# Label rows prepared in the first FFN's slot, a copy moved ahead of the signs on ScalarE, and a power moved up on GpSimd

## The diff under test

The loads of the label rows move from slot 8 to the slots before the first FFN. VectorE's ten operations and ScalarE's four on them move from slots 8 and 9 to slot 0, behind chunks 3, 5 and 7. On ScalarE the copy of the turned exponentials (`pt`), and the copies of the counts, stand ahead of the signs of the same chunk. On POOL the sum of `hb` is cut in two halves of two tiles, with the power and shift of `y`'s layernorm between them.

```diff
@@ SyncE
                 sp.dma_start(stage2[:, 0:2 * K, :], wl).then_inc(stage2_in, 16)
+
+            def load_labels():
                 for first in LABEL_ROWS:
                     sp.dma_start(lab_f[first:first + LABELS, :], lab).then_inc(lab_in, 16)
...
                 if j == -2:
                     load_w1(2)
+                    load_labels()
@@ POOL
+                def add_rows(i):
+                    pool.wait_ge(hg_ready, now.done(R, R))
+                    for r in HALVES[i]:
+                        nc.gpsimd.tensor_tensor(hb[now.j % 2][:, r, :], hb[now.j % 2][:, r, :], c1_r[:, now.p, :], ALU.add).then_inc(hb_ready, 1)
+
                 if now.there():
-                    pool.wait_ge(hg_ready, now.done(R, R))
-                    for r in range(R):
-                        nc.gpsimd.tensor_tensor(hb[now.j % 2][:, r, :], hb[now.j % 2][:, r, :], c1_r[:, now.p, :], ALU.add).then_inc(hb_ready, 1)
+                    add_rows(0)
...
                 if v.there():
                     pool.wait_ge(y_var, v.done(2, 2))
                     scale_and_shift(LN_Y, y_rstd, v.done(2, 1))
+                if now.there():
+                    add_rows(1)
@@ ScalarE
                         nc.scalar.activation(act_hi[:, c % RING, :], held[:, :], ACT.Copy, scale=SA).then_inc(act_hi_ready, 1)
+                    if c == 0 and a3.ends() and a3.group() < G - 1:
...
+                        nc.scalar.activation(counts[:, :], ps_counts[v.there()], ACT.Copy, scale=SL).then_inc(counts_ready, 1)
...
+                    if c == 0 and w.there():
+
+                        act.wait_ge(p_turned, w.done(1, 1))
+                        wait(act, mixed, w.done(2))
+                        nc.scalar.activation(pt[:, :, :].rearrange("p r i -> p (r i)"), ps_t[:, :], ACT.Copy).then_inc(pt_ready, 1)
                     for past, unit in enumerate((now, v, a2)):
...
                             nc.scalar.activation(over[:, l, :], adjt_in[:, :], ACT.Sign, bias=thresholds[:, l:l + 1]).then_inc(over_ready, 1)
-                    if c == 0 and a3.ends() and a3.group() < G - 1:
...
-                    if c == 0 and w.there():
...
-                    if c == 2 and j == LAST_MAP_SLOT + 1:
+                    if (j, c) == (0, 5):
                         prepare_labels()
@@ VectorE
                     nc.vector.tensor_tensor(wl_eye[:, :, :], wl_eye[:, :, :], both[:, :, s, :], ALU.add).then_inc(wl_steps, 1)
+
+            def step_labels():
                 dve.wait_ge(lab_in, 16 * 3 * len(LABEL_ROWS))
...
             def prepare_last():
-                dve.wait_ge(lab_stepped, 2 * len(LABEL_ROWS))
                 dve.wait_ge(wl_hi_ready, 1 + len(LABEL_ROWS))
...
+            def prepare_labels():
+                dve.wait_ge(lab_stepped, 2 * len(LABEL_ROWS))
+                dve.wait_ge(wl_hi_ready, len(LABEL_ROWS))
                 for first in LABEL_ROWS[1::2]:
...
                     if c == 4 and j == LAST_MAP_SLOT + 1:
                         prepare_last()
+                    if (j, c) == (0, 3):
+                        step_labels()
+                    if (j, c) == (0, 7):
+                        prepare_labels()
```

More of the change, by code:

```diff
@@ L753, in body @@
                         nc.scalar.activation(act_hi[:, c % RING, :], held[:, :], ACT.Copy, scale=SA).then_inc(act_hi_ready, 1)
[L754 to L762, removed]
                     if c == 0 and a3.ends() and a3.group() < G - 1:
@@ L775, in body @@
                         nc.scalar.activation(pt[:, :, :].rearrange("p r i -> p (r i)"), ps_t[:, :], ACT.Copy).then_inc(pt_ready, 1)
+                    for past, unit in enumerate((now, v, a2)):
+                        if not unit.ends() or unit.group() == G - 1 or (past, c) not in SIGNS[unit.apart()]:
+                            continue
+                        g = unit.group()
+                        act.wait_ge(adjt_loaded, g * 32 + 32)
+                        act.wait_ge(wl_steps, 2)
+                        wait(act, counted, g)
+                        for l in SIGNS[unit.apart()][past, c]:
+                            nc.scalar.activation(over[:, l, :], adjt_in[:, :], ACT.Sign, bias=thresholds[:, l:l + 1]).then_inc(over_ready, 1)
                     if c == 3 and w.there():
```

## The program it belongs to

```python
h = relu(layernorm(x))                              # x: 128 x 64 x 256
for l in range(3):
    si, sj = h @ attn_w[l, :d], h @ attn_w[l, d:]
    scores = leaky(si[:, :, None] + sj[:, None, :] + attn_b[l], 0.2)
    attn = softmax(where(adj + eye > 0, scores, -inf))
    u = layernorm(h + attn @ h) * g1[l] + beta1[l]
    ff = gelu(u @ W1[l] + b1[l]) @ W2[l] + b2[l]    # 256 -> 1024 -> 256
    h = layernorm(u + ff) * g2[l] + beta2[l]
x = x + h
r = relu(layernorm(x))
out = x + (r + sum_dir(r @ weights[dir].T) + bias[adj].sum(axis=2))   # adj picks rows of bias: 16 labels
```

## The kernel as it stood

| | |
|---|---|
| time, median of 3 runs | 1269.07 us (1265.95 to 1269.93) |
| the profiled execution: time, span | 1264.85 us, 1263.0 us |
| mean granted TensorE clock | 0.983 |
| PE busy | 1217.7 us (96%) |
| DVE busy | 1076.8 us (85%) |
| ACT busy | 1035.7 us (82%) |
| POOL busy | 861.8 us (68%) |

### Its profile

How to read it: one execution, slowest core, us unless ns; L and a number is a source line. 1 busy time by engine, 2 the same in 40 slices (tenths; PEclk the granted TensorE clock), 3 DMA queues, 4 the chain that set the end, 5 groups by cost and what they waited for, 6 DMA issues and landing times.

```text
span 1263.0 us, 25573 instructions
## 1 busy us (share of the span) xinstructions
PE 1217.7 (96%) x8704; PEld 810.5 (64%) x8704; DVE 1076.8 (85%) x3300; ACT 1035.7 (82%) x1684; POOL 861.8 (68%) x1149
## 2 busy tenths in 40 slices
PE   7899999989999999999999999999999999999996
PEld 5566666656666666666666666666666666666664
DVE  7888888888988989888988988898898979778775
ACT  4678887879888897988889888888988888787884
POOL 3457766766667766777687767768676776766782
PEclk7899999989999999999999999999999999999998
DMA  9222221302223323041322404132231311121133
GB/s 300 56 51 34 43 51 35 88 18 59 62 57 76 60 46 89 18 101 35 76 51 35 93 18 97 38 76 62 49 93 18 75 35 35 35 59 18 51 58 86
DMA packets 183538, 76.91 MB, mean 61 GB/s; under 512 B 152944, under 2 KB 179696, under 8 KB 183408
## 3 DMA queue, kind: packets, MB, share of 16 engines
q1 hardware_dynamic: 183408, 75.28, 27.6%
HBM read 33.84 MB, written 8.39 MB: 33 GB/s over the span
## 4 chain that ended last, share of the span: by engine, by line
PE 60%; ACT 20%; DVE 9%; issue 7%; POOL 4%; DMA 1%; SPq 0%; ACTq 0%; DVEq 0%; POOLq 0%
PE ps_f L1156 25%; PE ps_h L1143 24%; ACT ps_h L749 4%; ACT y L798 3%; DVE dots_junk L932 3%; PE ps_a L1210 3%; PE ps_a L1275 3%; ACT L749 3%; ACT L793 2%; DVE act_lo L900 2%; ACT act_hi L753 2%; ACT stage L813 2%; ACT stage L762 1%; POOL rstd L592 1%; PE ps_t L1248 1%
## 5 line engine op out<-in xcount | busy, mean ns | idle before, releaser
L1143 PE MATMUL ps_h<-ht,w_hi 128*128 128x512 f16 x1536 | 459.7, 381 | 17.7 <-DVE act_lo L900 8.4
L1156 PE MATMUL ps_f<-w_hi,act_hi 128*128 128x256 f16 x1536 | 419.8, 273 | 0.7 <-DVE y L955 0.6
L1156 PE MATMUL ps_f<-w_hi,act_lo 128*128 128x256 f16 x1536 | 419.3, 273 | 0.0
L1156 PE MATMUL ps_f<-w_lo,act_hi 128*128 128x256 f16 x1536 | 419.2, 273 | 0.0
L749 ACT ACTIVATE ps_h<-ps_h,b_f 128x512 f32<-128x512 f32 x384 | 251.5, 655 | 134.8 <-PE ps_h L1143 132.9
L900 DVE SCALAR_TENSOR_TENSOR act_lo<-ps_h,act_hi 128x512 f16<-128x512 f32 x384 | 258.5, 684 | 108.6 <-ACT act_hi L753 107.7
L592 POOL TENSOR_TENSOR rstd<-var,half 128x4 f32<-128x4 f32 x128 | 162.6, 1271 | 146.0 <-DVE neg_mean L915 139.5
L753 ACT ACTIVATE act_hi<-ps_h 128x512 f16<-128x512 f32 x384 | 229.3, 597 | 12.2
L1143 PEld LDWEIGHTS ps_h<-ht,w_hi 128*128 128x128 f16 x1536 | 148.3, 98 | 132.0 <-DVE act_lo L900 14.4
L1143 PE MATMUL ps_h<-ht,w_lo 128*128 128x512 f16 x768 | 229.8, 381 | 0.0
L1156 PEld LDWEIGHTS ps_f<-w_hi,act_hi 128*128 128x128 f16 x1536 | 150.3, 98 | 72.4 <-issue 22.2
(11 more groups left out here) (127 smaller groups left out, 1836.7 us busy)
## 6 DMA issues: line engine op xcount, KB each, us to landing
x_in<-in_x SPq DMA_DIRECT2D x16, 512.0 KB, 5.0
out<-stage SPq DMA_DIRECT2D x64, 128.0 KB, 2.4
stage<-in_x_moved SPq DMA_DIRECT2D x14, 512.0 KB, 4.9
stage<-in_w SPq DMA_DIRECT2D x6, 1024.0 KB, 9.1
adjt_in<-in_adj_t SPq DMA_DIRECT2D x30, 128.0 KB, 3.2
adj_in<-in_adj SPq DMA_DIRECT2D x16, 128.0 KB, 2.6
adj_in<-in_adj_moved SPq DMA_DIRECT2D x16, 128.0 KB, 3.0
attn_r<-in_attn_w SPq DMA_DIRECT2D x1, 768.0 KB, 5.6
```

The costliest lines, as they stand in the source:

```text
L1143: mm = nc.tensor.matmul(ps_h[(v.j * C + c) % HELD][:, :], a[:, v.p, k, c * P:(c + 1) * P], ht[v.j % 2][:, b, :, k, :], start=(k == 0 and n ...
L1156: mm = nc.tensor.matmul(ps_f[r // 2][:, r % 2, :], a[:, c % RING, r * P:(r + 1) * P], b[:, v.p, c, :], start=(c == 0 and r % 2 == 0 and n ...
```

## Measured

The edit saved 1.1% of the run time.

The changed kernel took 1254.39 us, the median of 4 runs (1253.68 to 1255.33), beside 1269.5 us for the kernel before (4 runs, 1265.95 to 1270.05). The ratio is 0.9887 with a 95% interval of 0.9867 to 0.9907: 15.1 us faster by the medians, 12 to 17 us by the interval. The forecast was 1261.6 us with a range of 1256.0 to 1267.0: the sign was right, and the gain was about twice what was forecast. Beside 25 runs of the kernel before that were taken with the first four experiments (median 1267.69 us) it would be 13.3 us.

What follows compares the result with a forecast made beforehand. TensorE, busy for 96% of the span, was taken to bound the kernel. The terms -7.3 (slot 9) + 2.3 (slot 0) - 2.0 (copies) - 0.5 (power) gave -7.5 us: 1261.6 us, range 1256.0 to 1267.0.

Steps and rivals of the forecast that it cites:

- the power of y's layernorm, moved up on POOL: Each slot: ScalarE normalises y about 1.5 us sooner, mostly where TensorE does not wait for it; 0.5 us gained.
- TensorE's waits between 300 and 1150 us: Between 300 and 1150 us TensorE idles for only some 8 us.
- The label rows' stop in slot 9: Slot 9: TensorE waits 4.18 us for a low half behind VectorE's label work; all expected back.
- the low clock behind it: Slot 9, after the stop: granted clock 0.50, then 0.72, for 4 us each; 3.1 us, all expected back.
- The price in slot 0: Slot 0: label work moved there makes TensorE wait about 1.5 us, other work adds about 0.8; costs 2.3 us.
- The clock held behind that stop: Slot 0: the stops are short, so the clock was expected to hold.
- The copies ahead of the signs: TensorE's waits for the copy of the turned exponentials: 2 us back of the 5.3 us after 52 us.
- The strongest other side: Slot 0: late low halves stop TensorE 4 us and lower its clock; first transposes delayed; about 1274 us; slower chance 0.05.

Runs made afterwards that it cites:

- the first four experiments: Changed kernel with POOL's old order, 1263.49 us; kernel before with only POOL's new order, 1256.71, only ScalarE's new order, 1263.95, or only the label rows in slot 0, 1265.7.

## Review

### Why the forecast was wrong

**The main cause: the power of y's layernorm, moved up on POOL between the two halves of hb's sum.** With only that put into the kernel before, it took 1256.7 us instead of 1267.7, 11.0 us less; with only that taken out of the changed kernel, it took 1263.5 us instead of 1254.4, 9.1 us more. The forecast allowed it 0.5 us, since ScalarE would normalise y sooner, but "mostly where TensorE does not wait for it". This is the step that failed.

The power did stand on TensorE's path, in slots 2 to 8 (a slot is the time in which TensorE works through the eight chunks, 0 to 7, of one unit's FFN). These lines of slot 4 in the trace of the kernel before show the chain; others between them are left out:

```profile
150.93 0.15 DVE L915 TENSOR_SCALAR neg_mean<-mv 128x4 f32<-128x4 f32 x1
...
151.60 1.21 DVE L985 SCALAR_TENSOR_TENSOR h_lo<-h,h_hi 128x1024 f16<-128x1024 f32 x1
151.63 2.15 POOL L592 TENSOR_TENSOR rstd<-var,half 128x4 f32<-128x4 f32 x1
152.62 0.51 ACT L793 ACTIVATE exps<-shifted,ln_sp 128x256 f32<-128x256 f32 x1
153.85 0.20 POOL L594 TENSOR_TENSOR shift<-neg_mean,rstd 128x4 f32<-128x4 f32 x1
154.09 1.09 ACT L798 ACTIVATE y<-y,shift,rstd 128x256 f32<-128x256 f32 x2 [0.96 <-POOL shift L594]
155.20 1.28 ACT L749 ACT_TABLE_LOAD   x1
156.50 0.66 ACT L749 ACTIVATE ps_h<-ps_h,b_f 128x512 f32<-128x512 f32 x1
157.19 0.60 ACT L753 ACTIVATE act_hi<-ps_h 128x512 f16<-128x512 f32 x1
157.82 0.69 DVE L900 SCALAR_TENSOR_TENSOR act_lo<-ps_h,act_hi 128x512 f16<-128x512 f32 x1 [1.11 <-ACT act_hi L753]
158.62 0.59 PE L1143 MATMUL ps_h<-ht,w_hi 128*128 128x512 f16 x2 [1.20 <-issue]
```

ScalarE waits 0.96 us for POOL's shift. Behind it in ScalarE's list stand a table load, chunk 5's gelu and its high half, and then VectorE's low half, each starting as soon as the one before is done. The first product of the next slot waits for that low half, since the hidden buffers are three deep: 1.20 us, which the view calls "issue" as it names no releaser. The matmul starts 0.1 us after the low half's end (157.82 + 0.69 = 158.51). The stop of 1.2 us was read as nobody's, and it began with POOL. The same stretch of the changed kernel:

```profile
151.07 1.02 POOL L595 TENSOR_TENSOR rstd<-var,half 128x4 f32<-128x4 f32 x1 [0.81 <-DVE neg_mean L929]
151.50 1.21 DVE L999 SCALAR_TENSOR_TENSOR h_lo<-h,h_hi 128x1024 f16<-128x1024 f32 x1
152.17 0.61 POOL L597 TENSOR_TENSOR shift<-neg_mean,rstd 128x4 f32<-128x4 f32 x1
153.46 1.08 ACT L806 ACTIVATE y<-y,shift,rstd 128x256 f32<-128x256 f32 x2
...
157.17 0.69 DVE L914 SCALAR_TENSOR_TENSOR act_lo<-ps_h,act_hi 128x512 f16<-128x512 f32 x1 [0.65 <-ACT act_hi L761]
157.96 0.59 PE L1161 MATMUL ps_h<-ht,w_hi 128*128 128x512 f16 x2
```

The shift is done at 152.8, before ScalarE comes to y, and TensorE does not stop: this slot lasts 23.35 us instead of 24.42, slots 3, 5, 6 and 7 some 23.06 instead of 24.0, and slots 2 to 8 together 6.35 us less.

Two things had made the shift late, and the longer is not the power's place. In the kernel before the power's input was ready at 151.08 (`neg_mean`), and the power began at 151.63, 0.55 us later, behind POOL's last addition. By then VectorE's low half of h had begun, 0.03 us ahead, and the power took 2.15 us where it takes 1.02 in the changed kernel, which begins it 0.43 us ahead of that low half. As an estimate from these rows, a power begun at 151.63 that took 1.02 us would have had the shift done near 152.92, and ScalarE was free for y at 153.13: it would not have waited. The same holds in each of slots 2 to 8, where the power took 2.05 or 2.15 us and the estimate leaves 0.1 to 0.2 us to spare. So what the new order gave there is, by this estimate, that the power no longer falls behind VectorE's low half; no run moved the one without the other.

With y's normalising put one chunk later on ScalarE, and POOL left as it was, the stop went as well (chunk 7 of slot 3 took 2.60 us instead of 3.54). That edit took both ScalarE's wait and the 1.1 us of y's first half from ahead of chunk 5's gelu; the power's move took the wait alone, and chunk 7 took 2.60 us with it too. Together the two runs leave the wait as what made the stop. The kernel with y one chunk later was slower all the same, 1276.2 us, since y's rows then came later to POOL and to VectorE behind it, and TensorE stopped elsewhere. The rest of the power's gain is in slots 12, 14 and 16, 1.0 to 1.1 us each with the power alone; in the slots just ahead of them, 11, 13 and 15, ScalarE had waited 0.92, 0.92 and 1.01 us for the shift, behind powers of 2.05 to 2.14 us. That makes 6.3 + 3.1 = 9.4 us, less the 2.2 us that slot 10 lost in the trace of that kernel; the 7 to 14 us of the interval hold either figure, and the traces don't show how the median's 11.0 us is made up.

**How it was missed.** The forecast read TensorE's waits between 300 and 1150 us, where 8 us are lost, and took them for the whole kernel. The stretch from 70 to 250 us loses 4.5 us in six stops that the view ascribes to no one, and a seventh, of 1.2 us, stands at 255 us.

**The label rows' stop in slot 9: its cost was right, but less of it came back.** The forecast booked 4.2 us for the stop and 3.1 us for the low clock behind it, 7.3 us in all, and expected the low half before TensorE asked for it. The two chunks that held them had indeed lasted 7.2 us more than the same chunks of slot 3, and became 6.25 us shorter with the label rows moved alone; a wait of 0.8 us for that low half stayed (1.3 us in the full change). And the slot became only 4.6 us shorter: while TensorE was late, nothing else that was late showed, and as soon as it was on time chunk 7 took 1.1 us more and chunk 3 0.45 us more. Slot 10 lost 0.8 us more. The label rows alone made 1265.7 of 1267.7 us, which the runs don't separate from no change, and as the last of the three parts they gave 1.7 us (1256.0 to 1254.4).

**The price in slot 0: the stop right, the sum near.** Forecast 2.3 us, with a stop of 1.5 us for chunk 3's low half; measured 1.4 us in the full change, with a stop of 1.41 us, and with the label rows alone 1.9 us and another 0.55 and 0.70 us in slots 1 and 2. The 5.3 us that VectorE's label work took in slot 9 were 6.0 us in slot 0, begun 0.5 us sooner than reckoned, so that the two misses all but cancel. The clock held behind that stop, as forecast.

**The copies ahead of the signs: right in size only by themselves.** Forecast 2 us; alone they gave 3.7 us (1 to 5 by the interval), on top of the earlier power 0.7 us, which the runs don't separate from nothing. In slots 12, 14 and 16 the late copy and the late power cost TensorE the same time: 0.6 us each with the copies alone, 1.0 to 1.1 with the power alone, 1.2 to 1.3 with both. The 3.5 us that TensorE waited for the copy between 300 and 1150 us were gone with the earlier power alone, and came down only to 1.7 us with the copies alone. The forecast added the parts as if each had a stop of its own.

**The strongest other side,** that slot 0 would stop TensorE for 4 us and cost it its clock, did not come. Chunk 3's low half came 3.8 us later in its slot, but in the kernel before it had been ready 2.3 us before TensorE asked for it (56.0 and 58.28 us), so the stop was 1.4 us.

### What to carry to other kernels

A stop of TensorE that the view ascribes to no one is still a stop: several of like length at the same place of a loop (here six of 0.8 to 1.2 us) are a chain through the other engines, and it is found by going back along the timeline from the matmul to the last short wait of any engine. At the far end of that chain, compare how long the instruction takes there with what it takes elsewhere: the power's 2.15 us beside its 1.02 said more than its place in the list. Where every engine works through a fixed list, a wait of 1 us on an engine that is busy for 82% of the span is as dear as one on the bound engine, if the rest of its list is due at once. And a stop that is taken away can be worth less than it lasts, because it hides whatever else is late (of 7.2 us here 4.6 came back in its slot); price it by the slot's length without stops (23.06 us here), not by the stop.

### What the runs showed of the hardware

The same power on POOL took 1.02 us in most places and 1.9 to 2.15 us in others. In the kernel before, VectorE's low half of h, an instruction with two inputs from SBUF, began 0.03 us ahead of it and took 1.21 us; 1.21 + 1.02 is 2.23, near the 2.15 + 0.03 from that start. In the changed kernel the power began first and took 1.02 us, the low half after it still took 1.21, and it was the short shift behind them that grew, from 0.20 to 0.61 us, and ended at 152.78, just after the low half's end at 152.71. Counted over the trace, 29 of 128 powers took over 1.5 us before (29.8 us more than at 1.02 each) and 3 did after; with POOL's order changed alone it was 3 as well. All 29 began while VectorE was in the low half of h (26) or in that of a weight (3), both instructions with two inputs from SBUF, and no other power began within one. So most of what the power's move gave was this 1.1 us, if the estimate above holds, and not the 0.5 us by which it followed its input sooner.

The Trainium skill has in the page "SBUF — State Buffer", section "Who interferes with whom", that a VectorE instruction with two SBUF inputs contends with a GpSimd instruction that reads SBUF. The same page of the Trainium skill, section "Summary: rules for kernel authors", adds that the second of the two to issue is blocked until the first finishes. The trace agrees for GpSimd behind VectorE (2.15 us instead of 1.02 for the power, 0.61 instead of 0.20 for the shift). The other way round it does not agree for the power: in the changed kernel the low half of h began at 151.50, while the power ran from 151.07 to 152.09, and still took 1.21 us, which is the median of the 48 in the kernel before (the shortest is 1.206). Here the measurement decides: a power of 128x4 did not hold VectorE up. A longer POOL instruction did: in slot 0 of the kernel before the low half of h began at 57.45 us while POOL was in its additions of 128x256 (56.61 to 58.02 us), and took 1.65 us.

Equal stops did not cost equal clock. After the 1.95 us wait in slot 10 of the changed kernel the granted clock fell to 0.50 for 3.4 us; with the label rows moved alone a 2.56 us wait at the same place left it at 1.00. What a low clock will cost is better put into the range of a forecast than into its sum.
